# x^T and four weights stored by the host in the order in which SBUF holds them, in an attention and quantized-matmul kernel on eight cores

## The diff under test

The host writes xf by sequence, chunk and partition, and w1t, w2t, w3t and w4 by partition, so that what one partition holds of a load lies in one run of HBM. In SBUF xT is ordered by chunk first. The same bytes go to the same partitions; the two loads of halves of w2t still take runs of 512 columns. The diff:

```diff
--- before.py
+++ after.py
@@ -39,9 +39,9 @@
         return nc.dram_tensor(name, shape, dt, kind="Internal").ap()
 
     xt = ext("xt", [B * S, D])
-    xf = ext("xf", [B * D, S])
-    w1t, w2t, w3t, w4 = (ext("w1t", [D, D]), ext("w2t", [D, D]),
-                         ext("w3t", [D, D]), ext("w4", [D, D]))
+    xf = ext("xf", [B * NTB * 128, 8 * TBW])
+    w1t, w2t, w3t, w4 = (ext("w1t", [128, 8 * D]), ext("w2t", [128, 8 * D]),
+                         ext("w3t", [128, 8 * D]), ext("w4", [128, 8 * D]))
     wt = ext("wt", [D, D])
     b1h, b2h, b3h = ext("b1h", [128, 8]), ext("b2h", [128, 8]), ext("b3h", [128, 8])
     b4h = ext("b4h", [128, D])
@@ -93,7 +93,7 @@
         rstd1_ac, x1_ac, exp_ac, rstd2_ac = (sem("rstd1_ac"), sem("x1_ac"),
                                              sem("exp_ac"), sem("rstd2_ac"))
 
-        xT = sb("xT", [128, 8, S], BF16)
+        xT = sb("xT", [128, NTB, 8, TBW], BF16)
         wqT = sb("wqT", [128, 8, D], FP8)
         ub = sb("ub", [128, D])
         qtt = sb("qtt", [128, 2, 8, 128], BF16)
@@ -176,7 +176,7 @@
                         e.wait_ge(p_ev, n - 3)
                     for c in range(8):
                         mm = e.matmul(ps[:, n % 4, :], A[:, c, fb * 128:(fb + 1) * 128],
-                                      xT[:, c, k * TBW:(k + 1) * TBW],
+                                      xT[:, k, c, :],
                                       start=(c == 0), stop=(c == 7))
                     mm.then_inc(p_mm, 1)
 
@@ -185,9 +185,9 @@
                     for h in range(2):
                         n = b * NPG + 64 + k * 8 + t4 * 2 + h
                         e.wait_ge(p_ev, n - 3)
-                        t0 = k * TBW + t4 * 128
+                        t0 = t4 * 128
                         for c in range(8):
-                            mm = e.matmul(ps[:, n % 4, :], xT[:, c, t0:t0 + 128],
+                            mm = e.matmul(ps[:, n % 4, :], xT[:, k, c, t0:t0 + 128],
                                           Wv[:, c, h * TBW:(h + 1) * TBW],
                                           start=(c == 0), stop=(c == 7))
                         mm.then_inc(p_mm, 1)
@@ -202,7 +202,7 @@
                     e.wait_ge(s_ev, (T * 8 + j - 4) // 2 + 1)
                 for c in range(8):
                     mm = e.matmul(ps[:, j % 4, :], qtt[:, i % 2, c, :],
-                                  xT[:, c, j * TBW:(j + 1) * TBW],
+                                  xT[:, j, c, :],
                                   start=(c == 0), stop=(c == 7))
                 mm.then_inc(s_mm, 1)
 
@@ -599,12 +599,12 @@
 
         def gpsimd(e):
             def rows(w, lo, hi):
-                return w[lo * 128:hi * 128, :].rearrange("(c p) o -> p c o", p=128)
+                return w[:, lo * D:hi * D].rearrange("p (c o) -> p c o", o=D)
 
             def x_load(b, k):
-                e.dma_start(out=xT[:, :, k * TBW:(k + 1) * TBW],
-                            in_=xf[b * D:(b + 1) * D, k * TBW:(k + 1) * TBW].rearrange(
-                                "(c p) t -> p c t", p=128)).then_inc(x_ld[k], 16)
+                r = (b * NTB + k) * 128
+                e.dma_start(out=xT[:, k].rearrange("p c t -> p (c t)"),
+                            in_=xf[r:r + 128, :]).then_inc(x_ld[k], 16)
 
             for p in range(4):
                 lo, hi = 2 * p, 2 * p + 2
@@ -749,9 +749,12 @@
         return np.ascontiguousarray(np.asarray(a, dtype=np.float32))
 
     x = f32(L0_attn_x)
+    def by_lane(w):
+        return f32(w.reshape(8, 128, D).transpose(1, 0, 2).reshape(128, 8 * D))
+
     shared = {
-        "w1t": f32(f32(L0_attn_W1).T), "w2t": f32(f32(L0_attn_W2).T),
-        "w3t": f32(f32(L0_attn_W3).T), "w4": f32(L0_attn_W4),
+        "w1t": by_lane(f32(L0_attn_W1).T), "w2t": by_lane(f32(L0_attn_W2).T),
+        "w3t": by_lane(f32(L0_attn_W3).T), "w4": by_lane(f32(L0_attn_W4)),
         "wt": f32(f32(L0_ffn_weight).T),
         "b1h": f32(f32(L0_attn_b1).reshape(8, 128).T),
         "b2h": f32(f32(L0_attn_b2).reshape(8, 128).T),
@@ -768,7 +771,9 @@
         xs = x[2 * c:2 * c + 2]
         in_maps.append({
             "xt": np.ascontiguousarray(xs.reshape(B * S, D)),
-            "xf": np.ascontiguousarray(xs.transpose(0, 2, 1).reshape(B * D, S)),
+            "xf": np.ascontiguousarray(
+                xs.reshape(B, NTB, TBW, 8, 128).transpose(0, 1, 4, 3, 2).reshape(
+                    B * NTB * 128, 8 * TBW)),
             **shared,
         })
     res = run_bass_kernel_spmd(nc, in_maps, core_ids=list(range(8)))
```

## The computation

```python
def attn(x, W1, b1, W2, b2, W3, b3, W4, b4):      # x: 16 x 4096 x 1024, float32
    Q = x @ W1 + b1
    K = x @ W2 + b2
    V = x @ W3 + b3
    scores = einsum('bse,bte->bst', Q, K) / sqrt(1024)
    out = einsum('bst,bte->bse', softmax(scores), V)
    return out @ W4 + b4

def ffn(x, weight):
    w_scale = mean(abs(weight)) + 1e-8
    w_quant = clip(round(weight / w_scale), -1, 1)
    a_scale = max(abs(x), axis=-1, keepdims=True) + 1e-8
    a_quant = round(clip(x / a_scale * 127, -128, 127))
    return einsum('bsi,oi->bso', a_quant, w_quant) * (w_scale * a_scale / 127)

x = layernorm(x + attn(x, ...))
x = layernorm(x + ffn(x, weight))
```

## The kernel as it stood

| what | value |
|---|---|
| time, median of 3 (lowest to highest) | 2624.18 us (2619.44 to 2624.51) |
| profiled execution: time, span of the slowest core | 2620.99 us, 2619.4 us |
| TensorE matmul busy | 2518.5 us, 96% of the span |
| VectorE, ScalarE busy | 1457.9 us (56%), 412.6 us (16%) |
| TensorE idle before the matmuls of L178 (projection of Q) | 37.1 us |
| DMA packets and bytes | 404209, 230.24 MB |
| median time from issue to landing: xT<-xf, qts<-QTs, w3s<-w3t, w4s<-w | 50.1, 3.5, 116.5, 128.3 us |
| 58 to 120 us: TensorE busy, DMA share | 50.09 of 62 us, 1.09 |
| 1336 to 1356 us: TensorE busy, DMA share | 0.34 of 20 us, 1.25 |

### Profiler output for the unedited kernel

How to read it: one execution, slowest core, us unless ns; L and a number is a source line. 1 busy time by engine, 2 the same in 40 slices (tenths; PEclk the granted TensorE clock), 3 DMA queues, 4 the chain that set the end, 5 groups by cost and what they waited for, 6 DMA issues and landing times.

```text
span 2619.4 us, 32963 instructions; the slowest of 8 cores (2606.4 to 2619.4 us)
## 1 busy us (share of the span) xinstructions
PE 2518.5 (96%) x11626; PEld 1135.9 (43%) x11626; DVE 1457.9 (56%) x3044; ACT 412.6 (16%) x499; POOL 116.1 (4%) x159
## 2 busy tenths in 40 slices
PE   6899989999999999999959999999999999999997
PEld 3344434444444444444424444444444444444443
DVE  0332546666666666666624443566666666666666
ACT  1002011221111111121100001111112122111111
POOL 2000000000000000000100000000000000000000
PEclk9899999999999999999979999999999999999998
DMA  9933133433433333334493201433333334333332
GB/s 162 180 100 105 49 73 73 81 85 89 92 89 90 81 81 81 81 83 88 90 195 109 89 1 21 81 89 92 82 81 81 81 81 85 92 90 92 86 77 61
DMA packets 404209, 230.24 MB, mean 88 GB/s; under 512 B 342736, under 2 KB 377552, under 8 KB 403536
## 3 DMA queue, kind: packets, MB, share of 16 engines
q1 hardware_dynamic: 367632, 150.53, 25.4%
q0 software_dynamic: 36272, 75.51, 12.9%
q10 hardware_dynamic: 144, 2.10, 0.2%
HBM read 114.31 MB, written 55.05 MB: 65 GB/s over the span
## 4 chain that ended last, share of the span: by engine, by line
PE 91%; DMA 4%; DVE 2%; SPq 1%; ACT 1%; issue 1%; POOL 0%; DVEq 0%; ACTq 0%; POOLq 0%
PE ps L204 33%; PE ps L230 33%; PE ps L190 8%; PE ps L217 8%; PE ps L178 6%; DMA qts<-QTs 2%; SPq L703 1%; PE ps L249 1%; DMA w2s<-w2t 1%; DMA PT<-Pb 1%; PE ps L146 1%; ACT Pb L582 0%; DVE QTs L319 0%; DVE scor L389 0%; DMA qtt<-qts 0%
## 5 line engine op out<-in xcount | busy, mean ns | idle before, releaser
L204 PE MATMUL ps<-xT,qtt 128*128 128x512 bf16 x4096 | 905.7, 380 | 13.0 <-DMA qtt<-qts 10.2
L230 PE MATMUL ps<-VP,PT 128*128 128x512 bf16 x4096 | 894.5, 379 | 0.0
L204 PEld LDWEIGHTS ps<-xT,qtt 128*128 128x128 bf16 x4096 | 400.9, 98 | 498.6 <-issue 17.3
L230 PEld LDWEIGHTS ps<-VP,PT 128*128 128x128 bf16 x4096 | 400.8, 98 | 483.3
L389 DVE TENSOR_SCALAR_CACHE_REDUCE scor<-ps 128x1024 f32<-128x1024 f32 x256 | 312.8, 1223 | 330.2 <-PE ps L204 321.6
L582 ACT ACTIVATE Pb<-scor,stats 128x4096 bf16<-128x4096 f32 x64 | 237.4, 3710 | 686.9 <-DVE stats L463 686.9
L178 PE MATMUL ps<-xT,A 128*128 128x512 bf16 x1024 | 232.1, 390 | 37.1 <-DVE QTs L319 37.1
L217 PE MATMUL ps<-wqT,aqT 128*128 128x512 fp8e4 x1024 | 236.5, 385 | 22.6 <-DMA aqT<-aqb 22.6
L190 PE MATMUL ps<-Wv,xT 128*128 128x512 bf16 x1024 | 221.5, 379 | 0.0
L512 DVE SCALAR_TENSOR_TENSOR attn<-ps,stats,r2b 128x512 f32<-128x512 f32 x128 | 96.1, 751 | 215.3 <-PE ps L230 202.7
L565 ACT ACTIVATE stats<-stats,epsln 128x1 f32<-128x1 f32 x64 | 18.8, 294 | 1088.1 <-DVE stats L409 1088.1
(11 more groups left out here) (78 smaller groups left out, 889.5 us busy)
## 6 DMA issues: line engine op xcount, KB each, us to landing
r2b<-xt POOLq DMA_DIRECT2D x64, 512.0 KB, 4.2
out<-x SPq DMA_DIRECT2D x64, 512.0 KB, 3.1
xT<-xf POOLq DMA_DIRECT2D x16, 1024.0 KB, 50.1
qts<-QTs SPq DMA_DIRECT2D x32, 512.0 KB, 3.5
qtt<-qts POOLq DMA_DIRECT2D x64, 256.0 KB, 4.4
r2b<-wt SPq DMA_DIRECT2D x16, 512.0 KB, 4.3
PT<-Pb SPq DMA_TRANSPOSE x256, 3.2
w1s<-w1t POOLq DMA_DIRECT2D x4, 512.0 KB, 15.5
```

Of the source, the lines that this page charges most:

```text
L204: mm = e.matmul(ps[:, j % 4, :], qtt[:, i % 2, c, :], xT[:, c, j * TBW:(j + 1) * TBW], start=(c == 0), stop=(c == 7))
L230: mm = e.matmul(ps[:, 4 + h, :], PT[:, c, :], VP[:, c, h * TBW:(h + 1) * TBW], start=(c == 0), stop=(c == NST - 1))
```

## Measured

The kernel now needs 1.5% more time.

The kernel takes 2660.82 us after the change, against 2624.18 us before: 36.6 us more, a ratio of 1.015 with a 95% interval of 1.0136 to 1.0164. The prediction was 2638 us, slower by 14. The span of the slowest core grew from 2619.4 to 2659.3 us, while TensorE is busy no longer (2514.5 us, 2518.5 before). Times are medians of all executions; the ratios leave out those in which the cores of a die ran at a lower granted clock and took longer.

What follows compares the result with a forecast made beforehand. TensorE is busy for 96% of the span, so loads matter only where it stands still for them. Terms -3 + 10 + 7, about 14 us slower, gave 2638 us, range 2606 to 2662.

Steps and rivals of the forecast that it cites:

- -3 in the opening: Opening: long runs save some 10% of load time, 2 or 3 us, entered in the sum as -3.
- +10 in the projection of Q: Projection of Q: first chunks lose 10 to 20 us, perhaps half returned by loads ending earlier; entered as +10.
- +7 at the batch turn: Batch turn: the last score tile's transposes end after the loads, not with them, plus 3 to 12 us; entered as +7.
- check of the turns: Batch turn: 315 transpose packets per engine, each alternating with one load packet, make 46 us, close to roughly 49.
- The first chunks of Q lose 10 to 20 us: Projection of Q: a store's 32 packets per engine at some 0.8 us take 26 us, against 15 before.
- An earlier end of the loads returns half of that: Projection of Q: loads ending earlier return perhaps half of the 10 to 20 us lost by the first chunks.
- Long runs save some 10% of the load time: Loads: 0.047 us per KB in packets of 14.6 KB against 0.053 for x^T, some 10% of load time.
- The rival: Before the projection: short runs hold loads back; about half of TensorE's 37.1 us waits vanish, 2603 us; faster 0.27.

## Review

### Why the direction was right and the size wrong

The main cause of the loss is that the DMA engines alternate between queues packet by packet where both have packets ready, and the change made the packets of the loads up to eight times longer. At the batch turn, where the second sequence's x^T is loaded beside the last transposes of the first, the trace counts 2993 transpose packets beside 2996 load packets in 20 us before the change, and 454 beside 464 after it. What shares the engines with the loads, the stores of Q^T and the transposes, is held back until the loads have drained, and TensorE waits for it. With all runs cut back to the old lengths and the new order kept, the kernel took 2614.19 us against 2660.82 with the change and 2624.18 before it. The Trainium skill, "DMA: Bandwidth & Descriptors", section "Queues, rings and completion order", says that an engine goes round its queues a packet at a time; the 454 to 464 agree. The same page, section "SWDGE vs HWDGE vs iDMA", calls packets of at most 4096 bytes preferable; here nothing cut a run to that size, as the queue of the loads, queue 0, went from 36272 to 19632 packets, exactly the 16640 fewer that one packet per run would give.

The prediction had this mechanism and forecast 14 us as -3 in the opening, +10 in the projection of Q and +7 at the batch turn; 36.6 came. The direction held; the sizes of all three terms were off, each to the same side. The projection of Q is where the sum failed most: +28.7 us in the median over the cores. The sum also took +10 where its own words, a loss of 10 to 20 us with half returned, give 5 to 10. And its check of the turns, 46 us against 49, tested little: it multiplies busy shares of a stretch of 50 us by the stretch, and so comes out near 50 whatever the order of the packets. The equal counts are what shows the turns.

- *The long runs save 2 or 3 us ahead of the projection of Q.* They do not: in the median over the cores its first matmul starts at 58.7 us instead of 56.8. The loads of W2's halves keep their short runs, and ahead of the matmuls with the second half TensorE stood 6.7 us in the median after the change, 3.0 before, and started them at 37.4 us instead of 36.1. With only the weights cut back to short runs it stood 3.6 us; why that half did not land earlier was not tried.
- *The first chunks of Q lose 10 to 20 us, because a store takes 26 us and not 15.* The store on the chain took 39.22 us, and the projection of Q lost 28.7 us. A packet of x^T did take the 0.8 us reckoned (0.80 in the mean from 80 to 92 us), but the reckoning was for x^T alone and left out W3 and W4, which follow in the same queue in packets of 16 KB as written and took 1.61 us each (104 to 115 us). Nor do its turns, 32 of 0.146 us or 4.7 us, give the store of before, which took 14 to 18. Left out were that the stores of two halves stand one behind the other, and that the first store's first packet came 4 us after its issue (5.5 us or more after the change). With x^T alone in short runs, and these weights in long ones, a store still took 32.60 us while they passed, and the projection took 16.5 us more than with all runs short. x^T in long runs alone cost 17.6 us.
- *An earlier end of the loads returns half of that.* This is the step that failed outright. The loads did end earlier: W4, the last, landed at 144.9 us before the change and at 123.2 us after it, on the slowest cores. But before the change TensorE ran the projection without a wait from 119.97 us on, beside the tail of the loads, so there was nothing to return. At 124.81 us after the change it had 96 more matmuls left than before at 119.97 us, some 21 us of work at 0.22 us each.
- *The batch turn loses 3 to 12 us.* It lost 13.7 us. The reckoning set the end of the last score tile's transposes against the end of the loads. It overlooked that another transpose, that of the quantized activations, goes first: TensorE waited 12.3 us for it before and 48.2 us after. The 16 matmuls of a quantized product and 32 of Q, which had run while the score tile's transposes were under way, now started only after the loads.
- *Long runs save some 10% of the load time.* Queue 0 moved 3.02 MB in 20 us of the batch turn before and 3.40 MB after, 13% more, while queue 1 went from 0.74 to 0.12 MB. The four queue figures add up to 3.76 and 3.52 MB: the engines did not carry more, they gave the transposes' share to the loads. Where queue 0 had the engines to itself, from 31 to 52 us, it moved 3.29 MB before and 3.44 after in the median core, some 5% more.

The rival, that the short runs themselves were what held the loads back and TensorE with them, falls: with all runs short again the kernel was faster and not slower. That the stores are slowed by the count of their turns and not by their bytes is shown by a kernel that left the long loads alone and stored Q^T in 128 runs of 4 KB instead of 512 of 1 KB: the stores landed in 17.5 us, against 39.2, and 15.0 us of the projection's loss came back. The batch turn, whose transposes it does not touch, stayed at 206.5 us, against 207.6.

### What to carry to other kernels

Before you lengthen the runs of a bulk load, look at what else is in flight on the DMA engines and who waits for it: if two queues show equal packet counts in the trace, a longer packet in one is a longer wait for every packet of the other. Long runs belong where nothing urgent shares the engines; beside small stores or transposes, short load packets keep these moving, or the small side's own runs are made longer. A bulk transfer that ends earlier earns nothing unless something waited for its end.

### What the hardware showed beyond that

The new order with the old run lengths, and the gaps that cut the runs, was faster than the kernel before, by a ratio of 0.9951 (0.9925 to 0.9977): nine of its ten executions took 2612.60 to 2615.90 us, and none of the 25 of the kernel before beside them took less than 2619.43. The median end of its cores is 2609.9 us against 2613.7, most of it in the projection of Q (118.2 us against 121.5). Whether the order in SBUF, the order in HBM or the gaps of 16 columns give this was not tried.

The waits also cost clock. From 1336 to 1384 us after the change, with TensorE all but idle, the granted clock was 0.54, near the lower of its two levels of 1.2 and 2.4 GHz, and the 16 matmuls that followed took 5.33 us on the chain, where 16 such took 3.45 us before the wait. At the turn this is no new cost: before the change the granted clock was 0.54 there too, from 1336 to 1356 us, and 32 matmuls of Q then took 9.84 us. In the projection of Q it is: from 66 to 104 us the granted clock was 0.69 after the change and 0.96 before.
